# Rows of an expert layer's tiles transposed by the DMA that loads them

## The diff under test

The slots keep their layout. A tile's rows are now loaded by a transposing DMA, which writes both halves with the features in the partitions, directly in the form that the first matmuls read; a second, small DMA brings the two words (place and gate) of each row. TensorE's two transposes per tile and ScalarE's copy are gone. The sums of the shares and of the offsets, which sat beside the transposes in two PSUM banks, now have the banks to themselves, and an offset group is made and copied in one piece of 512 columns instead of two of 256. The clamp of the variance moves from GpSimd to ScalarE, directly ahead of the root that reads it. The product of gate and reciprocal root moves from VectorE to ScalarE.

```diff
-        xs = [kb_room[:, n * ROW // 2:(n + 1) * ROW // 2].bitcast(F16) for n in range(XS_ROOM)]
-        xs += [sb(f"xs{n}", [P, ROW], F16) for n in range(XS_ROOM, NX)]
-        xsT = [sb(f"xsT{n}", [P, 2 * P], F16) for n in range(2)]
+        xsT = [kb_room[:, n * P:(n + 1) * P].bitcast(F16).rearrange("p (h t) -> p h t", h=2) for n in range(NX)]
+        words_of = sb("words_of", [P, NX, 2], U32)
...
 # sync
-                eng.dma_start(xs[j % NX][:, :].bitcast(U32), slots[bass.ds(rows[j % E], P), :]).then_inc(s_row[j % NX], 16)
+                here = bass.ds(rows[j % E], P)
+                eng.dma_start_transpose(xsT[j % NX], slots[here, 0:2 * D]).then_inc(s_row[j % NX], 16)
+                eng.dma_start(words_of[:, j % NX, :], slot_words[here, D:]).then_inc(s_row[j % NX], 16)
...
 # gpsimd
-            def var1(j):
-                eng.wait_ge(s_s2, j + 1)
-                if j >= 4:
-                    eng.wait_ge(s_std1, j - 3)
-                eng.tensor_scalar(vv[j % 4][:, :], s2[j % 4][:, :], 0.0, None, ALU.max).then_inc(s_vv, 1)
...
 # tensor
-            def turn(j):
-                eng.wait_ge(s_row[j % NX], 16 * (j // NX + 1))
...
-                for n in range(2):
-                    t = eng.transpose(to[:, n * P:(n + 1) * P], xs[j % NX][:, n * D:(n + 1) * D], ident16[:, :])
...
             def up(j):
                 addresses(j)
-                hi, lo = xsT[j % 2][:, 0:P], xsT[j % 2][:, P:2 * P]
-                eng.wait_ge(s_xsT, j + 1)
+                hi, lo = (xsT[j % NX][:, n, :] for n in range(2))
+                eng.wait_ge(s_row[j % NX], 32 * (j // NX + 1))
...
+            def offset_sums(g):
...
+                to = psX[g % 2][:, :]
+                mm(to, partsT[:, g * P:(g + 1) * P], part_rows[:, :], True, False)
+                mm(to, partsT[0:2 * GT * E, g * P:(g + 1) * P], part_rows2[:, :], False, True).then_inc(p_off, 1)
...
 # scalar
-            def turn_copy(j):
-                eng.wait_ge(p_xsT, j + 1)
...
-                copy(xsT[j % 2][:, :], psX[j % 2][:, 0:P].bitcast(F16)).then_inc(s_xsT, 1)
...
             def std1(j):
+                eng.wait_ge(s_s2, j + 1)
+                eng.activation(vv[j % 4][:, :], s2[j % 4][:, :], ACT.Relu).then_inc(s_vv, 1)
                 eng.wait_ge(s_vv, j + 1)
...
+            def gate_share(j):
+
+                eng.wait_ge(s_rs, rooted(j + LAG2))
+                eng.activation(rg[j % 4][:, :], rs2(j), ACT.Copy, scale=words_of[:, j % NX, 1:2].bitcast(F32)
+                               ).then_inc(s_rg, 1)
...
 # vector
-            def gate_share(j):
-
-                eng.wait_ge(s_rs, rooted(j + LAG2))
-                if j >= 4:
-                    eng.wait_ge(s_z, j - 3)
-                eng.tensor_tensor(rg[j % 4][:, :], rs2(j), xs[j % NX][:, 2 * D + 2:2 * D + 4].bitcast(F32), ALU.mult
-                                  ).then_inc(s_rg, 1)
```

More of the change, by code:

```diff
@@ L69, in build @@
         bank = [ctx.enter_context(nc.psum_tensor(f"bank{i}", [P, 512], F32)) for i in range(8)]
-        slots = nc.dram_tensor("slot_rows", (E * REGION + SPARE * P, ROW // 2), U32).ap()
+        slots = nc.dram_tensor("slot_rows", (E * REGION + SPARE * P, ROW), F16).ap()
+        slot_words = slots.bitcast(U32)
         w2_sums = nc.dram_tensor("w2_sums", (2, E * D), F32).ap()
@@ L224, in build @@
         CH = P + 2
-        XS_ROOM = (TILES - FIRST) * KEYS * 2 // ROW
-        xs = [kb_room[:, n * ROW // 2:(n + 1) * ROW // 2].bitcast(F16) for n in range(XS_ROOM)]
-        xs += [sb(f"xs{n}", [P, ROW], F16) for n in range(XS_ROOM, NX)]
-        xsT = [sb(f"xsT{n}", [P, 2 * P], F16) for n in range(2)]
+        xsT = [kb_room[:, n * P:(n + 1) * P].bitcast(F16).rearrange("p (h t) -> p h t", h=2) for n in range(NX)]
+        words_of = sb("words_of", [P, NX, 2], U32)
         rh = [sb(f"rh{n}", [P, 2 + FC * CH], F16) for n in range(3)]
@@ L305, in rh_all @@
             return rh[j % 3][:, 2:].rearrange("p (c n) -> p c n", c=FC)[:, :, 0:P]
[L308 to L318, removed]
+        SHARE_AT = 16
+        offsets_at = {SHARE_AT + 2 + 4 * g: g for g in range(GROUPS)}
         def group_done(g):
@@ L403, in build @@
         s_diff, s_gexp, s_gated, s_gate = (signal(n) for n in ("gate_diff", "gate_exp", "gates_in_rows", "gates"))
-        s_diag, s_share, s_shareT = (signal(n) for n in ("be2_diag", "shares", "sharesT"))
+        s_diag, s_share, p_share, s_shareT, p_off = (signal(n) for n in (
+            "be2_diag", "shares", "pe_shares", "sharesT", "pe_offsets"))
         s_gm, s_ss, s_ss3, p_tot, s_tot, s_scale, s_w1x = (signal(n) for n in (
@@ L418, in build @@
         s_place, p_place, s_tab, s_digits = (signal(n) for n in ("places", "pe_places", "tables", "digits_set"))
-        p_xsT, s_xsT, p_h, s_rh, s_rl, p_y, s_hsum, s_s2, s_vv, s_std1, s_u, s_ur, s_st2, s_ag2, s_std2, s_w, \
+        p_h, s_rh, s_rl, p_y, s_hsum, s_s2, s_vv, s_std1, s_u, s_ur, s_st2, s_ag2, s_std2, s_w, \
             s_rs, s_z = (signal(n) for n in (
-                "pe_xsT", "xsT", "pe_h", "r_hi", "r_lo", "pe_y", "sum", "square_diag", "var1", "std1",
+                "pe_h", "r_hi", "r_lo", "pe_y", "sum", "square_diag", "var1", "std1",
                 "affine", "relu2", "stats2", "aggr2", "std2", "gained", "rstd", "z"))
@@ L498, in sync @@
             eng.wait_ge(s_const, 1)
-            eng.dma_start(slots[E * REGION:, :].rearrange("(n p) r -> p n r", p=P), zero_rows[:, E:, :].bitcast(U32)
+            eng.dma_start(slots[E * REGION:, :].rearrange("(n p) r -> p n r", p=P), zero_rows[:, E:, :]
                           ).then_inc(s_zero, 16)
@@ L552, in sync @@
                     for e_ in range(E):
-                        eng.dma_start(slots[bass.ds(tails[e_], P), :], zero_rows[:, e_, :].bitcast(U32)).then_inc(s_zero, 16)
+                        eng.dma_start(slots[bass.ds(tails[e_], P), :], zero_rows[:, e_, :]).then_inc(s_zero, 16)
                 if j == WHOLE:
@@ L659, in payload_out @@
                 eng.indirect_dma_start(
-                    slots, bass.IndirectOffsetOnAxis(ap=pos[:, g % 2, k, i:i + 1], axis=0),
+                    slot_words, bass.IndirectOffsetOnAxis(ap=pos[:, g % 2, k, i:i + 1], axis=0),
                     pay[g % 2][:, k, i, :].bitcast(U32), None).then_inc(s_sc[g % 2], 16)
@@ L677, in answer @@
                 eng.indirect_dma_start(
-                    answers, bass.IndirectOffsetOnAxis(ap=xs[j % NX][:, 2 * D:2 * D + 2].bitcast(U32), axis=0),
+                    answers, bass.IndirectOffsetOnAxis(ap=words_of[:, j % NX, 0:1], axis=0),
                     z[j % NZ], None).then_inc(s_ans[j % NZ], 16)
             def offsets_added(g):
-                eng.wait_ge(s_off, 2 * (g + 1))
+                eng.wait_ge(s_off, g + 1)
                 eng.wait_ge(s_xout, 16 * 2 * (GROUPS - 1))
@@ L692, in answers_added @@
                 eng.dma_start(out_flat[g], ans_v[k, g], accum_op=ALU.add, max_dma_last_dim=8192).then_inc(s_sum[g], 16)
-            offset_at = {OFFSET_TILES[2 * g + 1] + 1: g for g in range(GROUPS - 1)}
+            offset_at = {p + 3: g for p, g in offsets_at.items() if g < GROUPS - 1}
             answers_at = {}
@@ L703, in gpsimd @@
             for p in range(SLOT_TILES + 4):
-                if 0 <= p - 1 < SLOT_TILES:
-                    var1(p - 1)
                 if 0 <= p - 4 < SLOT_TILES:
@@ L1064, in addresses, with shares_turned @@
                         eng.lower_ap(chunk(t, j, c))
-            def shares_turned(j):
+            def shares_turned():
                 eng.wait_ge(s_share, 1)
[L1069 to L1078, removed]
-                    eng.wait_ge(s_bias, 2)
[L1080 to L1086, removed]
+                to = psX[0][:, :].bitcast(BF16)
+                for g in range(GROUPS):
+                    t = eng.transpose(to[:, g * P:(g + 1) * P], parts[:, g, :, :].rearrange("p n e -> p (n e)"), ident_b[:, :])
+                t.then_inc(p_share, 1)
+            def offset_sums(g):
+                if g == 0:
+                    eng.wait_ge(s_bias, 2)
+                    eng.wait_ge(s_shareT, 1)
+                else:
+                    eng.wait_ge(s_off, g)
+                to = psX[g % 2][:, :]
+                mm(to, partsT[:, g * P:(g + 1) * P], part_rows[:, :], True, False)
+                mm(to, partsT[0:2 * GT * E, g * P:(g + 1) * P], part_rows2[:, :], False, True).then_inc(p_off, 1)
             eng.wait_ge(s_low, UP_BY_PE)
@@ L1090, in tensor @@
             up(1)
-            turn(2)
-            turn(3)
             eng.wait_ge(s_low, UP_BY_PE + DOWN_BY_PE)
@@ L1107, in tensor @@
                     up(p + 2)
-                if p + 4 < SLOT_TILES:
-                    turn(p + 4)
+                if p == SHARE_AT:
+                    shares_turned()
+                if p in offsets_at:
+                    offset_sums(offsets_at[p])
         @block.scalar
@@ L1326, in scalar, with share_copy, offset_copy @@
                     w_down(e_)
-            def turn_copy(j):
```

(26 more changed lines are left out.)

## The computation

```python
# E = 8 experts, K = 2 per token, D = 128, F = 512; xt: the 4096 normalized tokens
p = softmax(xt @ Wr + br)
probs, idx = top_k(p, K);  probs = probs / probs.sum(-1)
h = einsum('td,edf->etf', xt, W1) + b1
h = layernorm(relu(h), g1, be1)
y = einsum('etf,efd->etd', h, W2) + b2
y = layernorm(relu(y), g2, be2)
out = einsum('te,etd->td', gate, y)      # gate: probs at idx, else 0
x = x + out
```

## Baseline

| | |
|---|---|
| time, median of 3 runs | 335.02 us (331.86 to 336.42) |
| the profiled execution's own time | 336.06 us |
| its span in the trace | 334.1 us |
| TensorE matmul busy | 259.1 us (78%) |
| VectorE busy | 243.7 us (73%) |
| ScalarE busy | 216.9 us (65%) |
| GpSimd busy | 195.2 us (58%) |
| mean granted TensorE clock | 0.839 |

### One profiled run, no edit

One profiled execution on the slowest core, in us unless ns is written; L12 is line 12 of the kernel. 1 busy time (PEld: TensorE's weight loads), 2 busy tenths in 40 slices (PEclk: granted clock), 3 DMA queues, 4 the chain that ended last, 5 costly groups with the idle time before them and its releaser, 6 DMA issues.

```text
span 334.1 us, 10529 instructions
## 1 busy us (share of the span) xinstructions
PE 259.1 (78%) x2962; PEld 211.3 (63%) x2962; DVE 243.7 (73%) x1158; ACT 216.9 (65%) x745; POOL 195.2 (58%) x322
## 2 busy tenths in 40 slices
PE   2996889919496738857887799999999999998700
PEld 2573665716273523357786699888888888888600
DVE  1668758626645768746986699888888899999941
ACT  2447457528066584564767798988888788887730
POOL 9403657543517264832553566666776888888870
PEclk9978575785758555969979999999999999999955
DMA  6993771214113213530253322444454656665534
GB/s 184 354 278 108 204 241 52 73 33 110 51 32 78 90 56 87 148 89 8 76 144 101 85 66 68 89 91 98 83 96 87 110 107 128 117 130 117 96 73 126
DMA packets 37236, 36.43 MB, mean 109 GB/s; under 512 B 5574, under 2 KB 30854, under 8 KB 36731
## 3 DMA queue, kind: packets, MB, share of 16 engines
q1 hardware_dynamic: 29132, 21.07, 22.9%
q0 software_dynamic: 6896, 14.43, 20.0%
q10 hardware_dynamic: 1152, 0.27, 0.5%
HBM read 19.80 MB, written 17.52 MB: 112 GB/s over the span
## 4 chain that ended last, share of the span: by engine, by line
PE 27%; issue 20%; POOL 15%; DVE 14%; ACT 10%; another core or an unknown queue 7%; DMA 4%; DVEq 1%; ACTq 1%; POOLq 0%; SPq 0%
PE bank L719 15%; PE bank L723 9%; POOL answers L677 7%; POOL vv L673 4%; POOL out L692 2%; DMA w<-in_L_xattn_Wo 2%; POOL out L684 2%; DVE w2f L1635 2%; DVE vo L1861 2%; ACT ex L1167 1%; DMA w2f<-answers 1%; DVE kq L1854 1%; PE bank L769 1%; ACT xt L1190 1%
## 5 line engine op out<-in xcount | busy, mean ns | idle before, releaser
L659 POOL DMA_INDIRECT slot_rows<-pay,pos x64 | 65.6, 1024 | 55.5 <-DVE pos L1590 38.3
L677 POOL DMA_INDIRECT answers<-vo,kb_room x66 | 69.4, 1052 | 23.4 <-ACT vo L1381 9.3
L719 PE MATMUL bank<-xsT,w1h 128*128 128x128 f16 x568 | 56.2, 221 | 6.2 <-ACT xsT L1114 1.6
L723 PE MATMUL bank<-w2h,rh 128*128 x284 | 53.3, 223 | 4.5 <-issue 4.2
L723 PE MATMUL bank<-w2l,rh 128*128 x284 | 53.1, 223 | 1.2 <-issue 1.2
L723 PE MATMUL bank<-rh 128*128 128x129 f16 x284 | 53.2, 224 | 1.1 <-issue 1.1
L1348 ACT ACTIVATE rh<-bank 128x512 f16<-128x512 f32 x71 | 41.9, 590 | 17.8 <-remote 8.0
L719 PE MATMUL bank<-xsT,w1l 128*128 128x128 f16 x284 | 52.1, 221 | 0.0
L719 PEld LDWEIGHTS bank<-xsT,w1h 128*128 x568 | 43.4, 99 | 10.6 <-issue 8.2
L1854 DVE SCALAR_TENSOR_TENSOR kq<-bank,rh 128x512 f16<-128x512 f32 x71 | 47.9, 674 | 2.1 <-ACT rh L1348 2.1
L723 PE MATMUL bank<-w2h,kq 128*128 x284 | 41.0, 224 | 5.3 <-DVE kq L1854 2.6
(11 more groups left out here) (265 smaller groups left out, 683.8 us busy)
## 6 DMA issues: line engine op xcount, KB each, us to landing
kb_room<-slot_rows SPq DMA_DIRECT2D x66, 65.0 KB
out<-answers POOLq DMA_DIRECT2D x14, 256.0 KB
x_tok<-in_x SPq DMA_DIRECT2D x8, 256.0 KB, 7.2
w1f<-in_L_ffn_W SPq DMA_DIRECT2D x2, 1024.0 KB, 8.8
pay<-pay SPq DMA_DIRECT2D x8, 256.0 KB
out<-x SPq DMA_DIRECT2D x16, 128.0 KB
out<-w1f POOLq DMA_DIRECT2D x7, 256.0 KB
answers<-vo,kb_room POOLq DMA_INDIRECT x66
```

What stands on the lines that cost most here:

```text
L659: eng.indirect_dma_start(slots, bass.IndirectOffsetOnAxis(ap=pos[:, g % 2, k, i:i + 1], axis=0), pay[g % 2][:, k, i, :].bitcast(U32), None ...
L677: eng.indirect_dma_start(answers, bass.IndirectOffsetOnAxis(ap=xs[j % NX][:, 2 * D:2 * D + 2].bitcast(U32), axis=0), z[j % NZ], None).then ...
L719: return eng.matmul(dst, lhsT, rhs, start=start, stop=stop)
L723: return eng.matmul(dst, lhsT, rhs, start=start, stop=False, skip_group_check=True)
```

## Measured

The kernel now needs 1.3% more time.

The changed kernel takes 339.26 us (median of 10 runs, 336.42 to 343.82); the kernel before, run beside it, takes 336.55 us (10 runs, 331.86 to 338.65). The ratio is 1.0131, with a 95% interval of 1.0076 to 1.0186: slower by about 1.3%, some 4.4 us, where 11 us less had been forecast. Some executions of any of these kernels fall into a slower state; the ratios and their intervals use the others alone, so a ratio is not the quotient of the medians beside it, and the profiled execution of after (341.71 us, a span of 340.0 us) is one of the slower ones.

A forecast was written before the change was run, and what follows sets the result against it. The expert-tile loop, 2.22 us per tile with no engine full, was taken as bound by engine work plus variance handovers. Saving 9 us late and about 2 earlier gave 335 - 11 = 324 us, range 309 to 348.

The forecast's parts named there:

- The step that failed: Tile loads in the expert loop: 0.84 us of DMA room per tile and asking eight tiles ahead hide the transposing load's latency.
- 57% chance of faster: Whole kernel: chance 0.57 of being faster by over 2%, with 0.18 for within 2% and 0.25 for slower.
- The other terms of the sum: Expert-tile loop: 0.17 us saved on each of 54 tiles, 9 us; earlier tiles about 2 us; tail after 310 us unchanged.
- The floors: Busy time per expert tile after the change: TensorE 1.98 us, VectorE 1.86, ScalarE 1.76 to 2.02.
- the detour: Expert-tile loop: ScalarE's root waits for GpSimd's clamp, queued behind answer scatters, 0.3 us per tile; the change removes this.
- The pace of 2.05 us per tile: Expert-tile loop after the change: one tile every 2.05 us, where it took 2.22 us before.
- The prediction's rival: Expert-tile loop: transposing and companion loads cost 1.2 us more, DMA-bound near 2.58 us per tile, 354 us; slower-by-over-2% chance 0.25.

## Afterwards

### Why the prediction was wrong

**The main cause is the transposing load itself.** With the whole change kept and only this one instruction replaced by a plain load of the same bytes (which leaves the rows untransposed), the kernel took 329.92 us against 335.67 for the kernel before, 0.9748 of its time; with it, 1.0131. That is a factor of 1.039, about 13 us, and it turns a gain of 2.5% into a loss of 1.3%. Two more pairs that differ in nothing but this line gave 1.029 (both with the offset groups made in two pieces) and 1.027 (both without the additions to the output). With the transposing load kept, but the clamp of the variance put back on GpSimd and the gate product on VectorE, it took 340.69 us (1.0148): the loss does not need these two moves.

**The step that failed** is the one that set the load's price to nothing. It said that no row prices a transposing DMA, that the DMA engines had 0.84 us per tile left, and that a tile asked for eight tiles ahead hides plain latency. For the changed kernel the last part held: no engine waits between 190 and 310 us for the rows. (In two other kernels with transposing loads TensorE did wait for them, 4.0 us with the offset groups in two pieces and 2.8 us with the two moves put back.) But most of the price was not latency. With the same transposes issued, their data unread and nobody but the queue waiting for them, the kernel still took 1.0050 of the time before, 3.0 of the 3.8 points between plain and transposing loads. What the step left out is that the load costs by being issued and carried out: about 13 us in all, with 1.18 us of SyncE's issuing queue per tile in place of 0.33. The omission of an unpriced term, not a mis-sized one, is the error: a sum with a term that no row prices had no claim to a 57% chance of faster.

"VectorE: DVE Perf Modes" of the Trainium skill, section "The three transpose paths", gives 390 ns for a 128x128 bf16 transpose on TensorE and 1309 ns by the DMA's crossbar. No run here times one block by itself; the record of a load of two such blocks stands on SyncE's queue for 1177 ns, and that is not the time to its landing.

**The other terms of the sum held in direction.** Without the transposing load the change gave 335.67 - 329.92 = 5.8 us by the medians, 8.5 by the ratio, where 11 had been forecast. The part that the two moves (clamp and gate product to ScalarE) have in this is not shown by a run. The floors came out close: TensorE 2.00 us per tile (1.98 forecast), VectorE 1.89 (1.86), ScalarE 1.89 (1.76 to 2.02), with 191 ns for the clamp and 288 for the gate product, both inside the 0.166 to 0.296 us they were priced at. ScalarE's wait for GpSimd's clamp, 14.5 us between 190 and 310 us before, is gone. But taking the detour away in this manner was worth nothing by itself: the two moves made alone in the kernel before, with TensorE's two transposes per tile and ScalarE's copy still in place, gave 0.9986 (0.9931 to 1.0041). ScalarE then has the two operations more, and the loop's undisturbed turns take 2.09 us, so a gain from the wait may have been spent on them. Undoing the moves beside the transposing load made no difference either (1.0148 against 1.0131). Beside a plain load they were not tried without the rest.

**The pace of 2.05 us per tile was wrong in its form.** An undisturbed turn takes 1.83 us, faster than forecast. But about one in four takes 3.2 to 3.8 us: the signal that TensorE has finished a tile's first-layer matmuls reaches ScalarE's relu 1.5 to 2.0 us after the start of the last of them, where 0.23 us is the median. These waits add up to 17.3 us between 190 and 310 us with the transposing load, 10.5 us with plain rows, 1.4 us (a single one) where only the moves were made, and do not occur in the kernel before. The difference of 6.8 us between the first two is most of the 8.5 us by which the loop is longer with transposes. With the offset groups in two pieces it is 6.4 of 9.2 us, but without the additions to the output only 1.8 of 5.8. The average turn became 2.29 us.

**The prediction's rival had the right suspect and the wrong resource.** It supposed that the load and its companion cost 1.2 us more per tile, a figure that no row gave, and so forecast a loop bound by the DMA engines at 2.58 us per tile and 354 us. On SyncE's issuing queue the two do take 1.18 + 0.43 - 0.33 = 1.28 us more; that this lies near 1.2 is luck, as it is another resource. The DMA engines are busier late in the loop (0.79 from 270 to 310 us, against 0.62 before), but not full, and plain rows cut into as many packets (48,444 against 49,580 on that queue, 26.1% of the engines against 25.4%) took 0.9744, no more than whole rows. Neither packets nor their share of the engines over the span explain the price. That the measured 339 us lies within the forecast's range of 309 to 348 is no credit to the sum: it lies beyond the time before, on the side that the sum had ruled out and this rival had not.

**What the runs show of the mechanism.** With transposing loads SyncE's issuing queue is nearly full. Between 190 and 310 us its instructions fill about 102 of the 120 us, and it waits for free buffers for 2.7 us only; in the kernel before that wait is 46.8 us and with plain rows 25.1. In three other kernels with transposing loads (the two moves put back, the offset groups in two pieces, the data unread) the queue has no such wait at all, and a tile is issued every 2.28 to 2.29 us, about the pace of those loops. So the queue is a floor of its own that the prediction's list of engines did not have. Whether it sets the pace, or the late signals do and the queue only keeps up, is not shown: in the changed kernel TensorE does not wait for the rows between 190 and 310 us.

The price lies in the loop. First to last relu it is longer with transposes than with plain rows in all three pairs, by 8.5 us, by 9.2 (offset groups in two pieces) and by 5.8 (no additions), by one profiled execution of each. The start of the loop, 2.0 us later with transposes in the first pair, is 2.1 us earlier in the second, so no delay of it is shown. Early in the loop the first twelve tiles stand on the queue until 153.8 us, and the last group's payload copy behind them keeps GpSimd's scatter waiting 12.8 us, against 3.1 us with plain rows. A cost of that is not shown either: with the offset groups in two pieces this wait is 12.6 us with transposes and 5.5 without, and both kernels reach the fifteenth tile's relu at the same time, 183.3 and 183.5 us.

**What stays open.** In the loop the longer time goes with more late signals of TensorE, 12 against 8 in the first pair. Whether it is the issue on SyncE's queue or the moving of the data that multiplies them was not separated, nor is it known what makes a signal late at all. It is not the offset group made in one piece (with plain rows the late relus stay at the same eight tiles when it is made in two). It does not need the accumulating DMAs (without them more signals came late) or many packets (with plain rows in half-size pieces six came late, with whole rows eight). Code loads do not line up with them: with plain rows a packet of the instruction queues was under way in the 1.5 us before four of the eight late relus, and in 0.47 of all stretches of that length. Late signals came in every run without TensorE's two transposes per tile, and once or never in the two kernels that have them. Whether that is owed to the faster pace or to the order of TensorE's work was not tried.

### What to carry to other kernels

A transposing DMA is not a plain DMA with another layout: price it by one trial that swaps only that instruction for a plain load of the same bytes, before work is moved onto it, and look at its record on the issuing queue, at how long that queue still waits for free buffers, and at what waits behind it there. Count the issuing queue among the engines when floors are set up. A term for which the profile has no row belongs in the sum as a range, not as zero, even when the data are asked for long ahead and the DMA engines have room. And a wait that heads the list may be worth nothing once another engine has taken the work over: the one for GpSimd's clamp, 14.5 us in 120, was gone after the moves to ScalarE alone, and the time was the same (0.9986).

### What the runs showed of the hardware

- A transposing load of 128 rows of 256 float16 takes 1177 ns (median) on SyncE's queue where the plain load of the rows takes 333 ns, and with a second small load one tile can be issued every 1.92 us. "Advanced Engine Details and Errata" of the Trainium skill, section "X-Bar Transpose (TRN2)", says that such DMAs are as fast as regular ones. For loads of this size the runs of this case do not bear that out: the record on the queue is 3.5 times as long, and the kernel is 2.7 to 3.9% slower with them than with plain loads in three pairs. How long the transfer itself takes was not measured.
- Most of the price is paid also when nobody reads the transposed data and no engine waits for them: 1.0050, against 0.9748 with plain loads and 1.0131 with transposes that are read.
- Twice as many packets of a plain load cost nothing measurable here: 0.9744 in 256 pieces of 256 bytes, 0.9748 in 128 pieces.
- The signal of a tile's finished first matmuls can reach ScalarE 1.5 to 2.0 us after the start of the last of them (12 of 43 signals of the changed kernel, median 0.23 us), while TensorE has gone on with the next group in the turn shown, at a granted clock of 1.00 from 190 to 310 us.
- Leaving out 21 accumulating DMAs made the kernel slower, from 0.9748 to 1.0139 with plain rows and from 1.0131 to 1.0413 with transposes. Why is open; less traffic did not help in either.
